# New turn lists for the two streams on the four engines of a twelve-layer decoder kernel

## The diff under test

Only the strings of `ORDER` differ. Each has the same length and the same number of turns for each stream; no instruction is added, removed or altered, and the steps of a stream keep their order on each engine.

```diff
 ORDER = dict(
     tensor=(
-        "0100000000000110010001101001110110000110111000001110010100100001110011100011000101011110110011011101"
-        "1101001001011001100011110000010011010111011111011000100000101000000010011000101111100101011110110011"
-        "1110011101010010110001100010011000110010011001100100100101110111100111100110001110000001110000110111"
-        "0011110001100111100000111000101100011000000001100110010100011000001100111111111101101101100111111100"
-        "1100000011100001000011100111100011000110001100011011000110001110001110100111110011110111101110110011"
-        "00000101011001000011111100100011110001101101110111001101011001111000111"
+        "0100000000001001010001101111110000010011111110101000101100101100100101100010011000011101101110111100"
+        "1100110100000110110110001100100100101101010111100110010000010010000001010100011110011001011110101011"
+        "0111001111001010011000100110011001010100000100111010001101010101011101010111100001101000010110011011"
+        "0111101001111100110011001110011000000000101001100010001000111011011101110101110110101111011010111001"
+        "0100110000100001000001011110000110100110001100101011000110011100011111100011100111100111101110110011"
+        "00000101011010001111101001000011101010101011110110101101010011111001101"
     ),
     vector=(
-        "2000200021011002000000001111211201111110110000002220001000000010110011111110111111100100110000100011"
...
+        "2000200211020000000001011111012111210111000011002011201120111000000000101110111111110000011001100001"
...
     scalar=(
-        "0100000000111100111100000000000111100000111101100011111000011000010011100001111011110110011000111001"
...
+        "0000001010111001100001000000101111111101001100001100111111110000000000011110110111100011000111001101"
...
     gpsimd=(
-        "01000111000222222222111222220001110001110001110000000111111100011100011100011100011100110011"
+        "01000111000221112222222222220001110001110001110000000111111100011100011100011100011100110011"
```

More of the change, by code:

```diff
@@ L1666 @@
+        "0100110000100001000001011110000110100110001100101011000110011100011111100011100111100111101110110011"
+        "00000101011010001111101001000011101010101011110110101101010011111001101"
     ),
     vector=(
-        "2000200021011002000000001111211201111110110000002220001000000010110011111110111111100100110000100011"
-        "1100110011110100011001100110011000011010010000000000111111111011111111001100000000100011111110011001"
-        "0000111000000001001110011110011110011001111000011000001010000101110000010111000111111111110000111010"
@@ L1671 @@
-        "0011111000011110000111100001100000110011111100001111100011001100001000011100001110011111111111111110"
-        "000000100011001001110000100111111111111000001011001100111110011"
+        "2000200211020000000001011111012111210111000011002011201120111000000000101110111111110000011001100001"
+        "0111001110101101000110000111000010101100000000100011010111110111111110010011000000101101011110011000"
+        "0001100001000001100011010111010110111010011001000000101000101111000110001110100111111111110011011101"
@@ L1673 @@
+        "0111000011110000101100100101011101101001001111100101100100010010010010000001001110111111111111011101"
+        "000001000011001100000011101111011111110010010011001010111110011"
     ),
     scalar=(
-        "0100000000111100111100000000000111100000111101100011111000011000010011100001111011110110011000111001"
-        "1100001110001111011000110000100001110010000111100100111001111000111100110011000001110000110011000011"
-        "1001100110010010011001111001111110011110011001100011000011100111100100000111000001100000000001100001"
@@ L1678 @@
-        "1111100110000000111111111111001111001111000111111111111000000000000000000000001110100011001011001110"
-        "011111111111100111111110110000011000111111111000000000011110011111100110110100111"
+        "0000001010111001100001000000101111111101001100001100111111110000000000011110110111100011000111001101"
+        "0000101101100011100011101000001011100000011100101000101001001111011101110011000000110001110011000110"
+        "0100010101010110001001101111001111111011001100100010101011110011111001100010001000000000011010110000"
@@ L1680 @@
+        "1010110101111101111100001110110111110110111000111110000000001000000000000000001111101101010000101110"
+        "111111111111001111011101100001010011111101100000010001011110011111010110101101011"
     ),
     gpsimd=(
-        "01000111000222222222111222220001110001110001110000000111111100011100011100011100011100110011"
+        "01000111000221112222222222220001110001110001110000000111111100011100011100011100011100110011"
     ))
```

## The program it belongs to

```python
# x: 16 x 256 x 128; context: 16 x 64 x 128; everything float32
x = x + L0_attn(ln(x));   x = x + L0_xattn(ln(x), ctx);        x = x + L0_ffn(ln(x))   # 16 experts, capacity 32
x = x + L1_attn(ln(x));   x = x + L1_xattn(ln(x), ctx, mask);  x = x + L1_ffn(ln(x))   # fixed-point linear layers
x = x + L2_attn(ln(x));   x = x + L2_xattn(ln(x), ctx);        x = x + L2_ffn(ln(x))   # 8 experts, top 2
x = x + L3_attn(ln(x));   x = x + L3_xattn(ln(x), ctx, ctx);   x = x + L3_ffn(ln(x))   # low-rank experts, top 1
# the attentions: softmax(q k^T * scale) v, most of them with 16 heads of 8
```

## Baseline

| what | value |
|---|---|
| two timed runs | 407.15 and 420.84 us (median 414.0) |
| the profiled execution, its own time | 407.15 us |
| its span, first to last instruction, slowest core | 405.3 us (cores 403.3 to 405.3) |
| mean granted TensorE clock, the two dies | 0.841 and 0.845 of full speed |
| busy: PE, DVE, ACT, POOL | 335.0 (83%), 225.7 (56%), 188.5 (47%), 34.2 (8%) us |
| chain that ended last: PE, DVE, ACT, issue, POOL | 61%, 18%, 12%, 4%, 3% |

### One profiled run, no edit

How to read it: one execution, slowest core, us unless ns; L and a number is a source line. 1 busy time by engine, 2 the same in 40 slices (tenths; PEclk the granted TensorE clock), 3 DMA queues, 4 the chain that set the end, 5 groups by cost and what they waited for, 6 DMA issues and landing times.

```text
span 405.3 us, 6517 instructions; the slowest of 8 cores (403.3 to 405.3 us)
## 1 busy us (share of the span) xinstructions
PE 335.0 (83%) x2570; PEld 224.1 (55%) x2570; DVE 225.7 (56%) x630; ACT 188.5 (47%) x452; POOL 34.2 (8%) x58
## 2 busy tenths in 40 slices
PE   1889879897987987767577989999996899988874
PEld 1545545364655455433235779999994433455453
DVE  5664667665356475757787933312237880247453
ACT  2213315432522534699974585573550248533320
POOL 3005700000010011000000000000000000000010
PEclk9999986899987558996589999999998556875775
DMA  7998692000000000000000000000000000000000
GB/s 170 291 340 302 231 317 79 2 2 0 2 0 2 2 2 1 0 2 0 0 0 2 2 2 0 2 2 0 2 0 2 1 2 1 2 2 0 2 0 26
DMA packets 4366, 18.14 MB, mean 45 GB/s; under 512 B 1392, under 2 KB 2672, under 8 KB 3952
## 3 DMA queue, kind: packets, MB, share of 16 engines
q1 hardware_dynamic: 4336, 17.74, 14.1%
HBM read 17.47 MB, written 0.26 MB: 44 GB/s over the span
## 4 chain that ended last, share of the span: by engine, by line
PE 61%; DVE 18%; ACT 12%; issue 4%; POOL 3%; POOLq 0%; DVEq 0%; ACTq 0%
PE ps L1437 7%; PE ps L1450 7%; PE ps L547 5%; ACT e L704 4%; PE ps L531 3%; DVE negm L625 3%; PE ps L497 2%; PE ps L915 2%; PE ps L341 2%; PE ps L408 2%; ACT e L584 2%; PE ps L244 2%; PE ps L1259 1%; PE ps L1268 1%; PE ps L1239 1%
## 5 line engine op out<-in xcount | busy, mean ns | idle before, releaser
L175 POOL TENSOR_TENSOR rstd<-mv,neg_half 128x2 f32<-128x2 f32 x24 | 16.8, 698 | 350.0 <-DVE mv L147 308.2
L625 DVE TENSOR_REDUCE negm<-ps 128x8 f32<-128x512 f32 (+2 forms) x48 | 36.9, 814 | 2.7 <-PE ps L497 1.5
L1478 ACT ACTIVATE scratch<-ps,weights_sb 128x256 f32<-128x256 f32 x64 | 26.4, 472 | 21.1 <-PE ps L1450 20.7
L1437 PE MATMUL ps<-weights_sb,scratch 128*128 128x128 f32 x256 | 32.9, 278 | 0.0
L1437 PEld LDWEIGHTS ps<-weights_sb,scratch 128*128 128x128 f32 x256 | 32.0, 191 | 1.1 <-DVE x_sb L1514 0.2
L1514 DVE SCALAR_TENSOR_TENSOR x_sb<-ps,gate,x_sb 128x128 f32<-128x128 f32 x32 | 9.7, 346 | 38.8 <-PE ps L1439 38.8
L1450 PE MATMUL ps<-xnT,weights_sb 128*128 128x256 f32 x128 | 30.8, 383 | 0.0
L704 ACT ACTIVATE e<-ps,negm 128x256 f32<-128x256 f32 x64 | 29.7, 506 | 1.3 <-DVE negm L720 1.1
L584 ACT ACTIVATE e<-ps 128x512 f32<-128x512 f32 (+1 forms) x40 | 19.7, 534 | 18.0 <-PE ps L531 8.0
L531 PE MATMUL ps<-operands 32*64 32x256 f16 (+2 forms) x192 | 26.0, 357 | 2.5 <-DVE operands L635 0.9
L497 PE MATMUL ps<-operands 32*128 32x64 f16 (+2 forms) x288 | 21.0, 245 | 7.3 <-DVE operands L453 4.1
(11 more groups left out here) (342 smaller groups left out, 728.5 us busy)
## 6 DMA issues: line engine op xcount, KB each, us to landing
weights_sb<-in_weights SPq DMA_DIRECT2D x1, 6536.0 KB, 27.3
weights_sb<-in_weights SPq DMA_DIRECT2D x1, 4116.0 KB, 15.7
weights_sb<-in_weights SPq DMA_DIRECT2D x1, 1890.0 KB, 31.2
weights_sb<-in_weights SPq DMA_DIRECT2D x6, 257.5 KB, 9.1
weights_sb<-in_raw SPq DMA_DIRECT2D x1, 706.0 KB, 8.5
heads<-in_heads SPq DMA_DIRECT2D x1, 512.0 KB, 6.7
weights_sb<-in_raw SPq DMA_DIRECT2D x1, 384.0 KB, 6.7
weights_sb<-in_weights SPq DMA_DIRECT2D x1, 272.5 KB, 6.2
```

The source lines that it names most:

```text
L625: nc.vector.tensor_reduce(out, scores, X, ALU.max, negate=True).then_inc(V.sem, V.hit(L, "max", u))
L1437: nc.tensor.matmul(out, S.scratch[:, (e % 2) * 1024 + c * SEQ + t * P:][:, 0:P], W(L, "w2")[:, (e * MOE_C + c) * P:][:, 0:P], start=c == 0 ...
L1478: ins = nc.scalar.activation(S.scratch[:, (e % 2) * 1024 + (2 * i + c) * SEQ:][:, 0:SEQ], S.bank(n % 3)[:, c * SEQ:(c + 1) * SEQ], ACT.Gel ...
```

## Timing with the edit

Run time went up by 2.4%.

| | before | with the new turns |
|---|---|---|
| ratio to the kernel before | 1 | 1.0236, interval 1.0198 to 1.0275 |
| median, lowest and highest of all its runs | 416.4, 407.2, 420.8 us | 416.9, 414.7, 435.3 us |
| profiled execution, span of the slowest core | 405.3 us | 415.5 us |
| spans of the eight cores | 403.3 to 405.3 us | 404.7 to 415.5 us |
| PE busy, slowest core | 335.0 us | 343.0 us |

The kernel became slower by 2.4%. The two medians are nearly alike only because seven of the ten runs of the kernel before were disturbed ones, in which it took 416 us and more; the ratio rests on the others.

What follows compares the result with a forecast made beforehand. TensorE was taken to bound the kernel for most of the span, with unchanged work on every engine; 407 us less 8 us of filled idle time plus 3 us given back made 402 us, range 391 to 414.

Steps and rivals of the forecast that it cites:

- no order can win where TensorE is busy 72.31 of 73 us at full clock: From 235 to 308 us TensorE bounds the kernel, so a new order of turns gains nothing there.
- fill about a quarter of those 34 us, 8 us: TensorE's idle time in 47-75, 115-157, 157-205 and 308-365 us, together 34 us; finer merging fills 8 us.
- The 3 us to be given back where a turn stands before one that was ready: Loss of about 3 us from turns placed before ready ones, mostly in the ScalarE-bound stretch from 157 to 205 us.
- can undo or double: TensorE's granted clock could reverse or double the gain; higher in 115-157 and 308-365 us, it would bring several us more.
- The strongest way to the other side: Streams closer in the first third reach the ScalarE-heavy stretch together; ScalarE queues, low clock spreads, kernel takes 416 us.

Runs made afterwards that it cites:

- the new end: New turns only from the middle of the third layer's experts on, old turns before, against the kernel before: 410.6 to 412.1 us in four runs beside 407.1 us.

## Afterwards

### Why the prediction was wrong

The main cause: TensorE did the same matmuls more slowly; it did not wait more. As a mean over the eight cores the span went from 404.1 to 409.9 us, TensorE's busy time for the same 2570 matmuls from 331.6 to 338.9 us, and its idle time from 72.5 to 71.0 us. For the early part of the kernel the runs show how: the new order brings the two streams so close together that the first expert layer's top-k chain on VectorE is no longer covered by the other stream's matmuls, TensorE waits for it, and the dense matmuls behind the wait run at the low clock. For the later part, which costs about as much where it stands alone, the cause is open.

- That no order can win where TensorE is busy 72.31 of 73 us at full clock was nearly borne out: with the new turns it is busy 71.42 of these 73 us, again at full clock, and the third layer's experts, which run there, end only 2.9 us earlier where the new turns stand from their middle on alone.
- The step that failed first is the term by which the more frequent switches "fill about a quarter of those 34 us, 8 us" of TensorE's idle time. TensorE's idle time on the slowest core was 405.3 - 335.0 = 70.3 us and became 415.5 - 343.0 = 72.5 us; as a mean over the cores 1.5 us went, where 8 less 3 were forecast. More switches between the streams filled next to nothing; a count of switches says nothing of whether the turn that comes next has its inputs ready.
- The 3 us to be given back where a turn stands before one that was ready is the other mis-sized term, and it was looked for in the stretch from 157 to 205 us. The stretch from 75 to 115 us, where TensorE idled 40.00 - 33.77 = 6.2 us before, was in no term. With the new turns up to the end of the first expert layer alone the kernel took 1.0136 of the time before, with those behind it alone 1.0127, and the whole 1.0236. The early part cost 6.0 us on every later layer of the middle one of the eight cores, with as much idle time of TensorE as before on the slowest core (70.6 us) and 6.4 us more busy time.
- The clock was named as what "can undo or double" the gain and left without a term, so TensorE's busy time stood in the sum as unchanged. It grew by 7.3 us as a mean over the cores, more than any term of the sum but the 8 us. From 75 to 115 us, in the first expert layer, the granted clock on the slowest core went from 0.96 to 0.83. Since it has two levels, 2.4 and 1.2 GHz, that is 40 us x 2 x 0.04 = 3.2 us and 40 us x 2 x 0.17 = 13.6 us at the low level. In the stretch ahead of it, from 47 to 75 us, the clock rose from 0.82 to 1.00, which is 10.1 us less at the low level; so over both stretches the low clock on this core hardly grew (13.3 and 13.6 us); it moved onto the experts' matmuls. TensorE had waited 2.08 us for the top-k, was busy 0.30 of 2 us, and was then granted 0.50; the four matmuls behind it took 3.60 us where they had taken 2.00 us, and again 3.78 us for the other stream. On the eight cores TensorE waited 1.4 to 2.9 us for the top-k, before at most 0.4 us.
- How much is the chain: without two of its four rounds, 1.9 us for each stream, the kernel with the new turns went from 1.0236 to 1.0046, nearly 8 us, and the one with the old turns from 1 to 1.0004. As a mean over the cores TensorE's busy time fell from 338.9 to 332.0 us and its idle time did not (71.0 and 71.8 us): what the chain cost shows as matmuls that took longer. With the chain kept whole and TensorE given other matmuls while it waited, the clock was back at 0.96; these matmuls cost 8 us with the old turns (1.0202) and nothing with the new (1.0235 against 1.0236). Nothing was won by them either, so this shows what the low clock cost and is no remedy.
- The strongest way to the other side, that both streams come to the ScalarE-heavy stretch at once and ScalarE queues, was half right. The streams do run closer together, 7.6 us apart ahead of the first expert layer instead of 16.3 us. That the time foretold for it, 416 us, is near the measured one is luck, as they collide elsewhere, on VectorE's chain and by the clock from 75 to 115 us; in the stretch from 157 to 205 us, where ScalarE was to queue, it is busy 35.77 us, less than the 39.63 us before.
- The cores: a kernel's time is that of its slowest core. The eight cores ended within 2 us before and within 11 us with the new turns; the middle core lost 5 us and the slowest 10 us. Fast and slow cores differ in where the low clock falls: from 387 to 416 us the clock was 0.53 on core 4, which took 415.5 us, and 0.70 on core 0, which took 408.4 us. No term of the prediction stood for this.

The Trainium skill, page "TensorE: Matmul & The Clock Gate", section "Terms", gives the price of the low clock as the time spent in it times one less the share granted, so half of it. By that rule the 13.6 - 3.2 = 10.4 us more of low clock from 75 to 115 us are an estimated 5.2 us; the two streams left the first expert layer 8.6 and 3.8 us later, but the 10.1 us less from 47 to 75 us give 5 us back by the same rule, so that for both stretches together it foretells nearly nothing, where the trace shows both streams late. Over the whole span the rule would give nothing, as the mean clock of the slowest core is 0.842 before and 0.853 after; the trace does not agree there, since 8 us more were spent in matmuls. What the low clock costs here hangs, as far as these rows show, on which matmuls run under it.

Left open: the loss behind the first expert layer. With the new turns only from there to the middle of the third layer's experts the kernel took 1.0164 of the time before. In the trace 4.2 us of it have arisen by the end of the second cross attention, under a lower clock from 132 to 168 us on the slowest core (0.67, before 0.74), but core 0 has 0.76 both times, and no run took the clock away. With all new turns behind the first expert layer TensorE is, as a mean over the cores, not busier (331.0 us, before 331.6) but idle 2.6 us more. Nor do the parts add up: 1.0136 and 1.0127 apart are 1.0236 together, and the whole new order with the short top-k chain takes 1.0046, less than its later part alone. What the later turns cost seems to depend on when the streams come to them, and no run varied that by itself. The chain's own length and the clock behind it were not parted to the microsecond either. And why the cores part with the new end (400.6 to 409.0 us with it alone) was not tried.

### What to carry to other kernels

Before two instruction streams are merged anew, look for the long serial chains on one engine (here four top-k rounds, 3.7 us) and see that the other stream has matmuls ready under each of them. Here the distance between the streams counted in the early part, and that the engines changed more often between them filled next to no idle time. Price a gap in TensorE's work by what follows it: 2 us of waiting cost 1.6 us more in the next four matmuls alone. And look at all cores: a new order can leave the middle core 5 us behind and the slowest 10 us.

### What the runs showed of the hardware

- The mean granted clock tells little of the time. It was 0.842 at 405.3 us and 0.853 at 415.5 us; the busy time of TensorE for the same matmuls, 335.0 and 343.0 us, tells more.
- The same instructions in the same order ended on different cores of one execution between 404.7 and 415.5 us; of these 10.8 us 8.6 are TensorE's busy time for the same matmuls (334.4 and 343.0 us).
- A float32 matmul of 128x128 by 128x512 took 592 ns at the high level of the clock and 1061 ns at the low one (medians of eight).
- Matmuls that nobody reads can be free: 24 calls, 48 matmuls in the record, cost 8 us in one order and nothing in another, where with them the clock of the stretch was 0.96 instead of 0.83.
